# A recommendation tower on one core: row transposes, one half lookup and three layer steps stand elsewhere in TensorE's order

**Trace summary.** One profiled execution on the slowest core, in us unless ns is written; L12 is line 12 of the kernel. 1 busy time (PEld: TensorE's weight loads), 2 busy tenths in 40 slices (PEclk: granted clock), 3 DMA queues, 4 the chain that ended last, 5 costly groups with the idle time before them and its releaser, 6 DMA issues.

```text
span 113.1 us, 3688 instructions
## 1 busy us (share of the span) xinstructions
PE 103.5 (92%) x1646; PEld 78.5 (69%) x1646; DVE 64.6 (57%) x117; ACT 37.6 (33%) x63; POOL 66.0 (58%) x75
## 2 busy tenths in 40 slices
PE   4998999999999999979999979989999999686992
PEld 4963545454545469958887869888799798575880
DVE  4079999999999999999001703092105520318022
ACT  4011383726262628443202207232541227100320
POOL 2777776777777777778677777777777300000000
PEclk9999999999999999999999999999999999999999
DMA  1799999999998999821123212222221100000000
GB/s 54 233 267 300 249 274 248 260 225 247 213 217 216 236 307 236 264 55 46 52 46 75 51 48 59 61 54 52 55 65 52 48 3 0 6 6 0 0 0 7
DMA packets 5736, 13.81 MB, mean 122 GB/s; under 512 B 1844, under 2 KB 1844, under 8 KB 5720
## 3 DMA queue, kind: packets, MB, share of 16 engines
q1 hardware_dynamic: 3544, 9.11, 31.3%
q0 software_dynamic: 2176, 4.46, 16.3%
HBM read 13.57 MB, written 0.00 MB: 120 GB/s over the span
## 4 chain that ended last, share of the span: by engine, by line
PE 44%; DVE 38%; issue 9%; DMA 4%; ACT 2%; SPq 0%; DVEq 0%
DVE onehot L582 21%; PE layer_ps L324 14%; PE gram L308 12%; DVE rest L592 10%; PE layer_ps L291 8%; PE layer_ps L354 5%; DMA ids_wide<-small_ids 4%; DVE low L595 3%; PE turned L246 2%; PE layer_ps L363 2%; DVE grams L567 2%; DVE cols L450 2%; PE layer_ps L318 2%; ACT pairs L484 1%; ACT ids L490 1%
## 5 line engine op out<-in xcount | busy, mean ns | idle before, releaser
L227 POOL DMA_INDIRECT rows<-table,ids_sb x68 | 65.2, 959 | 21.9 <-issue 20.4
L582 DVE TENSOR_SCALAR onehot<-ids,row_number 125x512 bf16<-125x512 f16 x72 | 23.4, 394 | 4.0 <-ACT ids L490 4.0
L567 DVE STREAM_TRANSPOSE grams<-gram 128x896 f32<-128x896 f32 x4 | 7.3, 1836 | 20.3 <-PE gram L308 20.3
L308 PE MATMUL gram<-cols 128*32 128x28 f32 x1024 | 13.2, 196 | 2.4 <-DVE cols L450 1.1
L308 PEld LDWEIGHTS gram<-cols 128*32 128x32 f32 x1024 | 11.0, 109 | 5.0 <-issue 3.7
L450 ACT COPY cols<-turned 128x512 f32<-128x512 f32 (+1 forms) x14 | 13.1, 950 | 0.6 <-PE turned L246 0.6
L324 PE MATMUL layer_ps<-pairs,w1p 126*128 126x128 f32 x96 | 11.6, 278 | 0.7 <-ACT pairs L484 0.7
L324 PEld LDWEIGHTS layer_ps<-pairs,w1p 126*128 126x128 f32 x96 | 11.0, 192 | 1.2 <-issue 1.2
L274 PE MATMUL gram<-onehot,rest 125*128 125x512 bf16 x48 | 11.3, 379 | 0.4 <-DVE rest L592 0.4
L274 PE MATMUL gram<-onehot,table 125*128 125x512 bf16 x48 | 11.4, 379 | 0.3 <-DMA table<-table 0.3
L592 DVE TENSOR_TENSOR rest<-table 125x1024 f32<-125x1024 f32 x9 | 11.3, 1260 | 0.0
(11 more groups left out here) (47 smaller groups left out, 93.6 us busy)
## 6 DMA issues: line engine op xcount, KB each, us to landing
table<-table SPq DMA_DIRECT2D x9, 448.0 KB
ids_wide<-small_ids SPq DMA_DIRECT2D x9, 256.0 KB, 7.0
rows<-table,ids_sb POOLq DMA_INDIRECT x68, 6.7
w1p<-w_pairs SPq DMA_DIRECT2D x1, 756.0 KB
w1d<-w_dense SPq DMA_DIRECT2D x1, 512.0 KB, 5.7
w2s<-w SPq DMA_DIRECT2D x1, 512.0 KB, 10.7
table<-table SPq DMA_DIRECT2D x9, 52.0 KB
dense_sb<-dense SPq DMA_DIRECT2D x1, 256.0 KB, 7.5
```

Source lines behind the costliest of these rows:

```text
L227: pool.indirect_dma_start(rows[:, t, n, :], None, tables[n], bass.IndirectOffsetOnAxis(ap=ids_sb[:, t, f - 1:f].bitcast(U32), axis=0)).the ...
L308: last = pe.matmul(gram_rows[Q * k:Q * (k + 1), q, 0:G], one, one[:, 0:G], start=True, stop=True)
L567: dve.transpose(by_sample, by_column).then_inc(gram_turned, 1)
L582: dve.tensor_scalar(onehot[:, j % HOTS, c, :], ids16[0:VP, j % 2, :], row_number[:, c:c + 1], None, ALU.is_equal).then_inc(onehot_ready, 1)
```

**Timings so far.**

| what | before |
|---|---|
| time, median of 3 runs | 115.57 us (115.24 to 115.72) |
| profiled execution: its own time / its span | 114.86 / 113.1 us |
| TensorE (PE) busy | 103.5 us, 92% of the span |
| VectorE (DVE) busy | 64.6 us, 57%; nine tenths and more of the slices up to 51 us |
| copy of half a lookup by ScalarE (L500) | 0.60 to 0.62 us |
| late gram piece of tile 2, 128 matmuls, no wait ahead of it | 1.82 us |
| last gather issued by GpSimd | from 87.69 us, 0.94 us |

**Reference program.**

```python
e = jnp.stack([tbl_f[ids[:, f]] for f in range(26)], axis=1)          # 512 x 26 x 128
combined = jnp.concatenate([dense[:, None, :], e], axis=1)            # 512 x 27 x 128
pairs = jnp.einsum('bfd,bgd->bfg', combined, combined)[:, iu, ju]     # 351 pair products, upper triangle
h = jnp.concatenate([dense, pairs, dense], axis=1)                    # 512 x 607
h = jnp.maximum(h @ W_top1 + b_top1, 0.0)                             # 512 wide
h = jnp.maximum(h @ W_top2 + b_top2, 0.0)                             # 256 wide
y = h @ W_top3                                                        # 512 x 1
```

**Patch.** It changes the order of work on TensorE, and with it that of the copies on ScalarE and VectorE; no matmul of the result is added or left out. Row transposes (2,0), (2,2), (3,1) and (3,2) stand earlier; (3,4) stands inside layer 2 of tile 2, (2,3) ahead of layer 2 of tile 0; the second half lookup of table 6 stands ahead of the first half of table 8; layer 3 of tiles 0 and 1 stands behind the pair transposes of the next tile. Table 0's two subtractions are each done in two halves, with waits to match. The first load of ids is issued by ScalarE instead of SyncE. The warm-up is 18 products of 92 columns instead of 13 of 128.

```diff
-WARM = 13
+WARM = 18
+WARM_COLS = 92
...
-                sp.dma_start(ids_wide[:, j % 2], ...).then_inc(wide_landed[j], 16)
+                if j > 0:
+                    sp.dma_start(ids_wide[:, j % 2], ...).then_inc(wide_landed[j], 16)
...
+        def first_chunks(j):
+            return (0, VC // 2) if j == 0 else (0,)
...
             def turn_pairs(t):
                 pe.wait_ge(gram_halved, t + 1)
                 if t > 0:
                     pe.wait_ge(pairs_copied, t)
+                    pe.wait_ge(h2_relued[1], t)
...
                     look_up_half(j, 0)
+                if j == FULL + 1:
+                    look_up_half(FULL, 1)
             early, late = range(0, Q // 2), range(Q // 2, Q)
             transposes(1, 3)
             transposes(1, 4)
-            look_up_half(FULL, 1)
-            pe.wait_ge(found_copied, RESIDENT)
+            pe.wait_ge(found_copied, found_count(RESIDENT - 1, 0))
             wait_for_tile(0)
             gram_part(0, early)
             look_up_half(FULL + 1, 1)
             gram_part(0, late)
             look_up_half(FULL + 2, 1)
+            transposes(2, 0)
             layer1_dense(0)
...
             turn_pairs(0)
-            transposes(2, 0)
             transposes(2, 1)
             layer1_pairs(0)
+            transposes(2, 2)
             gram_part(1, late)
-            transposes(2, 2)
-            layer2(0, range(C1))
             transposes(2, 3)
+            layer2(0, range(C2), range(C1))
             transposes(2, 4)
             layer1_dense(1)
...
             gram_part(2, early)
+            turn_pairs(1)
             layer3(0)
-            turn_pairs(1)
             transposes(3, 0)
             layer1_pairs(1)
+            transposes(3, 1)
             gram_part(2, late)
-            layer2(1, range(C1))
+            layer2(1, range(C2), range(C1))
             layer1_dense(2)
+            turn_pairs(2)
             layer3(1)
-            turn_pairs(2)
-            transposes(3, 1)
+            transposes(3, 2)
             layer1_pairs(2)
-            transposes(3, 2)
-            layer2(2, range(C1))
             transposes(3, 3)
+            layer2(2, [0], range(C1))
             transposes(3, 4)
+            layer2(2, [1], range(C1))
...
+            act.dma_start(ids_wide[:, 0], ...).then_inc(wide_landed[0], 16)
             convert_ids(0)
...
-                dve.tensor_tensor(rest[0:VP, b], table_words[:, b], table_halves[:, b, 1::2],
-                                  ALU.subtract).then_inc(rest_ready, 1)
+                for first in first_chunks(j):
+                    words, upper = of_chunks(j, first)
+                    dve.tensor_tensor(rest[0:VP, b, words], table_words[:, b, words], table_halves[:, b, upper],
+                                      ALU.subtract).then_inc(rest_ready, 1)
...
-            copy_groups([(2, 0), (2, 1)])
+            copy_groups([(2, 0), (2, 1), (2, 2)])
             turn_gram(1)
-            copy_groups([(2, 2)])
+            copy_groups([(2, 3), (2, 4)])
             halve_gram(1)
-            copy_groups([(2, 3), (2, 4)])
             copy_y(0)
+            copy_groups([(3, 0), (3, 1)])
             turn_gram(2)
```

More of the change, by code:

```diff
@@ L182, in uses, with found_count @@
             return (1 + t * NG + k + BANKS - 1 - b) // BANKS
+        half_order = [(FULL, 0), (FULL + 1, 0), (FULL, 1), (FULL + 2, 0), (FULL + 1, 1), (FULL + 2, 1)]
+        def found_count(j, h):
+            return FULL + half_order.index((j, h)) + 1
         def beside_lookup(j):
@@ L187, in beside_lookup, with of_chunks, split_count @@
             return beside.get(j, [])
+        def first_chunks(j):
+            return (0, VC // 2) if j == 0 else (0,)
+        def of_chunks(j, first):
+            end = first + VC // len(first_chunks(j))
+            return slice(first * D, end * D), slice(2 * first * D + 1, 2 * end * D, 2)
+        def split_count(j, c):
+            return 1 + c // (VC // 2) if j == 0 else j + 2
         block = ctx.enter_context(nc.Block())
@@ L196, in _ @@
                     sp.wait_ge(ids16_ready, j - 1)
-                sp.dma_start(ids_wide[:, j % 2], small_ids[j:j + 1, :].to_broadcast([P, TILES * P])).then_inc(wide_landed[j], 16)
+                if j > 0:
+                    sp.dma_start(ids_wide[:, j % 2], small_ids[j:j + 1, :].to_broadcast([P, TILES * P])).then_inc(wide_landed[j], 16)
                 if j >= TABLES:
@@ L253, in part_of, with wait_for_part @@
                 return (table_halves[:, b, upper], rest_halves[:, b, upper], low[:, b, c * D:(c + 1) * D])[part]
-            def wait_for_part(j, part):
+            def wait_for_part(j, part, c):
                 if part == 0:
                     pe.wait_ge(table_landed[j], 32)
[L259 to L262, removed]
+                    pe.wait_ge(onehot_ready, VC * j + c + 1)
+                elif c in first_chunks(j):
+                    pe.wait_ge((rest_ready, low_ready)[part - 1], split_count(j, c))
             def look_up(j):
@@ L269, in look_up @@
                 for part in range(PARTS):
-                    wait_for_part(j, part)
                     for c in range(VC):
-                        if part == 0:
-                            pe.wait_ge(onehot_ready, VC * j + c + 1)
+                        wait_for_part(j, part, c)
                         last = pe.matmul(found_ps[j % 2], part_of(j, part, c), onehot[:, j % HOTS, c, :],
@@ L282, in look_up_half @@
                     pe.wait_ge(found_copied, j - 1)
-                if h == 1 and j == RESIDENT - 1:
-                    pe.wait_ge(found_copied, RESIDENT + 1)
                 for part in range(PARTS):
-                    if h == 0:
-                        wait_for_part(j, part)
                     for c in range(VC):
-                        if h == 0 and part == 0:
-                            pe.wait_ge(onehot_ready, VC * j + c + 1)
+                        if h == 0:
+                            wait_for_part(j, part, c)
                         last = pe.matmul(found_half_ps[h][j - FULL], part_of(j, part, c),
@@ L343, in layer1_pairs, with layer2 @@
                         last.then_inc(h1_done[n // 2], 1)
-            def layer2(t, ns):
+            def layer2(t, ms, ns):
                 pe.wait_ge(w2_landed, 16)
@@ L349, in layer2 @@
                     pe.wait_ge(y_copied, t)
-                for m in range(C2):
+                for m in ms:
                     for n in ns:
@@ L364, in layer3, with keep_warm @@
                 last.then_inc(y_done, 1)
-            def keep_warm(count):
+            def keep_warm(count, width=P):
                 for _ in range(count):
-                    pe.matmul(turned[:, 1, 0, :], identity[:], identity[:], start=True, stop=True)
+                    pe.matmul(turned[:, 1, 0, 0:width], identity[:], identity[:, 0:width], start=True, stop=True)
             pe.wait_ge(identity_ready, 1)
-            keep_warm(WARM)
+            keep_warm(WARM, WARM_COLS)
             for j in range(RESIDENT):
@@ L440, in _ @@
             layer1_pairs(LAST)
-            layer2(LAST, range(2))
-            layer2(LAST, range(2, C1))
+            layer2(LAST, range(C2), range(2))
+            layer2(LAST, range(C2), range(2, C1))
             layer3(LAST)
@@ L497, in copy_found_half @@
             def copy_found_half(j, h):
-                act.wait_ge(found, RESIDENT * h + (j - FULL if h else j) + 1)
+                act.wait_ge(found, found_count(j, h))
                 act.copy(cols[:, 2 * h:2 * (h + 1), :, j].rearrange("d t b -> d (t b)"),
                          found_half_ps[h][j - FULL]).then_inc(found_copied, 1)
+            act.dma_start(ids_wide[:, 0], small_ids[0:1, :].to_broadcast([P, TILES * P])).then_inc(wide_landed[0], 16)
             convert_ids(0)
@@ L515, in _ @@
                     copy_found_half(j, 0)
+                if j == FULL + 1:
+                    copy_found_half(FULL, 1)
             both = range(2)
             copy_groups([(1, 3), (1, 4)])
-            for j in range(FULL, RESIDENT):
-                copy_found_half(j, 1)
+            copy_found_half(FULL + 1, 1)
+            copy_found_half(FULL + 2, 1)
             copy_pairs(0)
@@ L522, in _ @@
             relu_h1(0, both)
-            copy_groups([(2, 2)])
+            copy_groups([(2, 2), (2, 3)])
             relu_h2(0, both)
-            copy_groups([(2, 3), (2, 4)])
+            copy_groups([(2, 4)])
             copy_pairs(1)
@@ L528, in _ @@
             relu_h1(1, both)
+            copy_groups([(3, 1)])
             relu_h2(1, both)
             copy_pairs(2)
-            copy_groups([(3, 1)])
+            copy_groups([(3, 2)])
             relu_h1(2, both)
-            copy_groups([(3, 2)])
-            relu_h2(2, both)
-            copy_groups([(3, 3), (3, 4)])
+            copy_groups([(3, 3)])
+            relu_h2(2, [0])
+            copy_groups([(3, 4)])
+            relu_h2(2, [1])
             copy_pairs(LAST)
@@ L591, in subtract_upper @@
```

(24 more changed lines are left out.)

**Estimate beforehand.** TensorE, working nearly without a gap from table 0 on, was taken to set the time; 1.4 us at the start and table 8 plus 1.5 us later made about 2.9 us, from 115.57 to 112.7 us, range 111.4 to 114.2 us.

**After the run.** The edit cost 4.2% of the run time.

The changed kernel takes 120.01 us (median of 4 runs, 119.44 to 120.79) against 115.41 us before (115.04 to 115.72): ratio 1.042, 95% interval 1.0374 to 1.0466. It is 4.6 us slower. The profiled execution took 119.44 us.

What follows compares the result with a forecast made beforehand.

Steps and rivals of the forecast that it cites:

- can only close gaps: All of TensorE's work: the change takes away nothing it computes, so it only closes gaps, about 2.9 us in all.
- The start and table 8: TensorE's waits at table 0 and in table 8: net 1.4 us back, after a new wait of 0.3 us.
- around table 0: TensorE's waits for table 0 and its first subtraction: about 0.6 us back, uncertain because of ScalarE's load of ids.
- 0.8 were expected: Table 8: half lookup covers two waits for VectorE, about 1.1 us, but 0.3 us returns as a new wait.
- The waits for copies from there on: From the first gram on, earlier transposes and moved layers hide copies that TensorE waits for: 1.5 us in sum.
- the four waits: Waits for copies: (2,2) before the gram 0.42 us, layer 3 twice 0.22 us, last tile's gram 1.09 us.
- the discount: Last tile's gram: only 0.6 of 1.09 us counted, as the piece took 1.28 us after its wait, 1.82 elsewhere.
- The gathered rows: Last rows are gathered early enough: last gather issued at 87.69 us, its transposes at about 92 us.
- The way to a slower end that I named: Late ids load, slower grams and a new wait before tile 0: end near 116.3 us; chance of slower 0.05.
- a late load of the ids: At the start, ScalarE's load comes late and shares DMA engines with table 0; TensorE starts about 1.5 us later.
- a new wait ahead of tile 0: Before the first gram, ScalarE's copy of table 8 is uncovered: about 0.3 us, over 1 us in the slower case.

**Why the prediction was wrong.**

**The main cause.** Two things in the change that the prediction put at nothing cost 8.1 us together: without both of them the kernel takes 111.87 us, with both 120.01 us. The larger one is a wait for a table's load that the change repeats for each of eight chunks. These 63 more instructions wait for nothing. But they, and 20 more of the new warm-up, shift the boundaries of the 256-instruction blocks in which TensorE's program is fetched, and two pieces of the gram (the small products of all pairs, 128 in a piece) then ran into a boundary before the next block was there. TensorE stood still in them for 1.39 and 2.19 us, and after each stall it ran 3.4 us at half clock. Waiting once per table again, and nothing else, brought 120.01 us to 114.86 us. The same 63 waits put into the untouched kernel brought it from 115.53 to 119.97 us. 192 further satisfied waits on top of the change, 255 in all and so almost a whole block, brought 115.17 us. The smaller one is the time of the new warm-up: with the old one back, and nothing else, the changed kernel took 115.64 us. One at a time, on top of the 111.87 us, the waits cost 3.8 us and the warm-up 3.0 us; 1.4 us more came only with both.

**The step that failed** was the sentence that the change "can only close gaps", as it takes away nothing that TensorE computes. It counted only products and waits for other engines, and so put what else the change does to TensorE's program at nothing. The program itself has to arrive, and the profile before showed signs of it: 13 packets of kind "instruction", and two idle times inside gram pieces, 0.59 and 0.33 us, that no semaphore explains. The prediction passed over both. An idle time released by "issue" in the middle of a run of equal products is worth asking about before predicting.

**The warm-up** is not in the prediction's sum at all. 18 products of 92 columns have nearly as many columns in all as 13 of 128 (1656 and 1664). But in the trace each product is two passes, so they are 36 passes instead of 26, and a pass took about as long in either shape: 0.22 us with 92 columns (7.99/36), 0.21 to 0.22 us with 128 (5.39/26 to 5.84/26). Their count set the time, not their columns. Table 0's products began 1.67 us later than before, and the first eight took 2.38 us; behind the old warm-up they took 1.90 to 2.24 us. In the kernel with one wait per table they took 3.37 us (in the slowest of its ten executions), and the products behind them began at 12.51 us, instead of 9.65 us with the old warm-up too: 2.9 of the 3.0 us that the warm-up cost there. Why the first products are slower behind the new warm-up stays open. The 4.4 us that the old warm-up alone brought back are not all of the start: the stalls were still there (1.29, 1.69 and 1.80 us), but in the profiled execution no half clock followed them, which in the changed kernel had made a pair layer 4.28 us long instead of 2.84 and the last tile's dense layer 2.05 instead of 1.05.

**The order of work** was predicted rightly in the main. With the old warm-up and one wait per table the kernel takes 111.87 us, 3.7 us under the kernel before (115.53 us); 2.9 us were forecast. The start of the same work in the three profiled executions, in us:

| work | before | changed | warm-up and waits as before |
|---|---|---|---|
| early gram, tile 0 | 55.18 | 55.83 | 53.98 |
| early gram, tile 2 | 77.59 | 77.32 | 75.63 |
| late gram, tile 2 | 83.83 | 87.02 | 82.01 |
| early gram, last tile | 97.06 | 98.30 | 93.26 |
| late gram, last tile | 99.81 | 104.37 | 96.02 |
| pair transposes, last tile | 104.12 | 108.71 | 100.77 |

From the last column to the middle one the loss grows by 1.85 us up to the first gram (warm-up), by 3.3 us between the early and the late gram of tile 2 (5.01 less 1.69: the 1.39 us stall and a pair layer of 4.28 us instead of 2.84), and by 3.3 us between those of the last tile (8.35 less 5.04: the 2.19 us stall, and half clock behind it); the 0.4 us by which the sum passes the last row's 7.94 is a short stall that the last column has itself.

- The start and table 8 were to give 1.4 us by the first gram; with the old warm-up and one wait per table it begins 1.2 us earlier. Of the 0.6 us that were expected around table 0, 0.3 came: the products with the table's second part (`rest`) began at 9.65 us, 9.94 before, and still waited 0.27 us for VectorE. The other 0.9 us came behind it, where 0.8 were expected.
- The waits for copies from there on were to give 1.5 us. 2.6 us came by the last tile's early gram (97.06 less 93.26, less 1.2). Of these, 0.6 us is no wait for a copy: it is the stall of 0.59 us at a block's boundary in tile 1, which the kernel before had and this one has not. The other 2.0 us is near what the four waits make in full: 1.95 us, less a new one of 0.22 us ahead of tile 0's pair layer that the prediction had not seen. I had taken 0.5 us off because the last tile's piece took 1.28 us after a wait and others 1.82; it took 1.29 us without any wait ahead of it, so the discount was wrong. By the end the stalls at boundaries count for little: 0.92 us before, 0.78 us here.
- The gathered rows came in time, though the gathers began 2.7 us later (5.68 us instead of 3.01).
- The way to a slower end that I named, a late load of the ids and a new wait ahead of tile 0, was the wrong one. Table 0's products did begin 1.67 us later, but for the warm-up: with the old one they began at 7.33 and 7.40 us, before the change at 7.64 us. In the changed kernel TensorE was idle for about 0.1 us ahead of tile 0's gram (from 55.69 to 55.83 us), and VectorE's share of the chain of waits fell from 38% to 2%.

What stays open is when the half clock follows a stall. The changed kernel had it in all four executions, the one with the old warm-up and stalls of 1.29 to 1.80 us in some of ten, the kernel before with 63 more waits and stalls of 1.19 to 1.80 us in one of four, the kernel before as it was in one of 19. Open too is what TensorE still waits for in the 1.3 to 1.5 us between the end of a packet of instructions and the end of a stall.

**What to carry to other kernels.**

On an engine with a long unrolled program, count instructions as well as time: a run of short ones that goes through a block of 256 in less time than the next block takes to arrive stops at its end, and a few harmless waits or warm-up products far ahead decide where. When a reordering that should help makes a kernel slower, look for idle times released by "issue" inside runs of equal instructions, number them modulo 256, and try the same order with the old number of instructions before giving the order up. A wait that an earlier one has already satisfied can come out of the loop; whether that helps a given kernel depends on where the boundaries then fall.

**What the runs showed of the hardware.**

TensorE's program comes in packets of 16384 bytes, 256 instructions. In 15 stalls the packet that was needed next started 0.6 to 1.7 us after TensorE had passed the boundary before; 2.2 to 2.9 us lay between the packet's start and TensorE's next instruction, and 1.3 to 1.5 us between the packet's end and it. The Trainium skill, in "Runtime: NRT & Kernel Launch", section "Instruction fetch mechanics", states that instructions are refilled in 16 KiB blocks of 256 while the current one runs, and that crossing a boundary is mostly hidden. The trace agrees on the block. Of the 13 boundaries that TensorE passes in the changed kernel 11 show no stall; at the other two it stood still for 1.39 and 2.19 us.

A satisfied wait on TensorE cost no time that shows: with 255 of them added, the lookups' products behind table 0's first eight are as long as with none (1.89 and 1.04 us for eight), and the kernel took 115.17 us against 114.86.

With 92 columns instead of 128 a warm-up pass was no shorter, 0.222 us against 0.207 to 0.225. The first eight products of table 0 behind it took 2.38, 3.11 and 3.37 us in three kernels, against 1.90 to 2.24 us behind the old warm-up in four.
